# In the edge loop of a graph layer, a row gather waits for the sum of the tile five back instead of six back

### Which function is being tuned?

```python
sj, vj = xs[idx_j], xv[idx_j]                # gather a row of 512 per edge
h = softplus(f_ij @ Wf1 + bf1) - log(2)      # 20 -> 128
W = (h @ Wf2 + bf2) * rcut_ij[:, None]       # 128 -> 6 x 128
m_s, m_v = s2 * W[:, :2*F], v2 * W[:, 2*F:4*F, None]
agg = segment_sum(x_ij, idx_i, num_segments=n)
x = x + gnn(layernorm(x));  x = x + experts(layernorm(x))
```

### What was edited?

The row gather of tile t waits until TensorE has finished the sum of tile t-5 (before: t-6). The first wait is at tile 5 (before: tile 6). The ring keeps its six buffers, and every other wait stays.

```diff
 GRING = 6
+BEHIND = 5
@@ def gather_source(t):
-                    if t >= GRING:
-                        hold(pool, s_done, 2 * (t - GRING + 1), pool_passed)
+                    if t >= BEHIND:
+                        hold(pool, s_done, 2 * (t - BEHIND + 1), pool_passed)
                     nc.gpsimd.indirect_dma_start(
                         out=gath[:, t % GRING, :], out_offset=None, in_=table_d,
```

### Where does the old version spend its time?

The page is one execution under the profiler, slowest core; times in us unless marked ns, Lnnn a source line. Parts: engine busy times, 40 slices in busy tenths (PEclk is TensorE's granted clock), DMA queues, the critical chain, the costliest instruction groups (busy, mean ns, idle before and its releaser), DMA issues. The chain is left out here.

```text
span 1605.1 us, 26818 instructions
## 1 busy us (share of the span) xinstructions
PE 1391.3 (87%) x7203; PEld 782.7 (49%) x7203; DVE 1037.7 (65%) x2403; ACT 804.3 (50%) x2038; POOL 849.8 (53%) x923
## 2 busy tenths in 40 slices
PE   7887988888888888888888888888889789999997
PEld 2553444444444444444444444444457455555553
DVE  8996777777777777767777777777687632212110
ACT  7883555655566555555565555655565311111111
POOL 4675565666566665665566665666551033444411
PEclk9997999999999999999999999999999989999999
DMA  7324333333333333333333333333342525555541
GB/s 222 159 63 135 88 93 102 103 103 91 103 98 94 105 104 96 105 106 99 97 103 90 92 94 84 90 91 90 90 94 82 168 60 177 166 152 152 150 94 16
DMA packets 66656, 172.60 MB, mean 108 GB/s; under 512 B 15016, under 2 KB 23576, under 8 KB 65975
## 3 DMA queue, kind: packets, MB, share of 16 engines
q0 software_dynamic: 44208, 105.65, 24.8%
q1 hardware_dynamic: 22398, 66.38, 12.5%
HBM read 148.64 MB, written 18.08 MB: 104 GB/s over the span
## 5 line engine op out<-in xcount | busy, mean ns | idle before, releaser
L1169 PE MATMUL PS<-prod,oneh 128*64 128x256 f32 x2052 | 513.4, 392 | 131.3 <-DVE region_s L969 64.9
L560 POOL DMA_INDIRECT gath<-table_d,recs x342 | 323.2, 945 | 309.0 <-PE PS L1162 163.7
L1169 PEld LDWEIGHTS PS<-prod,oneh 128*64 128x64 f32 x2052 | 262.4, 139 | 368.5 <-issue 165.2
L1162 PE MATMUL PS<-prod,oneh 128*64 128x256 f32 x1368 | 378.1, 399 | 19.6 <-issue 18.2
L549 POOL DMA_INDIRECT recs<-rec_d,inv_i x342 | 323.0, 944 | 120.5 <-issue 106.9
L1150 PE MATMUL PS<-wf_sb,h_t 128*128 128x512 f32 x684 | 335.1, 613 | 4.9 <-issue 4.9
L957 DVE TENSOR_TENSOR prod<-PS,gath 128x768 f32<-128x768 f32 x342 | 323.9, 947 | 0.0
L722 ACT ACTIVATE oneh<-oneh,recs 128x64 f32<-128x64 f32 x1026 | 274.7, 336 | 85.1 <-DVE oneh L946 47.4
L955 DVE TENSOR_TENSOR prod<-PS,gath 128x256 f32<-128x256 f32 x342 | 143.6, 420 | 219.5 <-remote 110.6
L969 DVE TENSOR_TENSOR region_s<-region_s,PS 128x512 f32 x342 | 232.4, 680 | 33.2 <-issue 27.0
L729 ACT COPY PS<-c_rep 128x512 f32<-128x512 f32 x338 | 185.9, 581 | 108.1 <-DVE prod L957 84.3
(11 more groups left out here) (259 smaller groups left out, 1449.9 us busy)
## 6 DMA issues: line engine op xcount, KB each, us to landing
region_r<-wu SPq DMA_DIRECT2D x16, 512.0 KB
region_r<-wd SPq DMA_DIRECT2D x16, 512.0 KB
region_u<-wu SPq DMA_DIRECT2D x16, 512.0 KB
region_u<-wd SPq DMA_DIRECT2D x16, 512.0 KB, 6.6
recs<-rec_d,inv_i POOLq DMA_INDIRECT x342
gath<-table_d,recs POOLq DMA_INDIRECT x342
region_u<-rec_in SPq DMA_DIRECT2D x1, 5168.0 KB, 21.5
rec_d<-region_u SPq DMA_DIRECT2D x1, 5168.0 KB
```

Of the source, the lines that this page charges most:

```text
L560: nc.gpsimd.indirect_dma_start(out=gath[:, t % GRING, :], out_offset=None, in_=table_d, in_offset=bass.IndirectOffsetOnAxis(ap=recs[:, q % ...
L1162: return nc.tensor.matmul(PS[0:WIDE, bank, half * 2 * FDIM:(half + 1) * 2 * FDIM], oneh[:, slot, 0, :], prod[:, slot, 2 * half:2 * half + ...
L1169: return nc.tensor.matmul(to, oneh[:, slot, 1 + i, :], prod[:, slot, P_Q:P_B + i + 1:1 + i, :], start=i == 0, stop=i == 2, skip_group_chec ...
```

### What were the times without the change?

| | us |
|---|---|
| median of 3 runs (lowest, highest) | 1604.26 (1602.08, 1605.06) |
| the profiled execution's own time | 1606.88 |
| its span | 1605.1 |
| TensorE busy | 1391.3 (87%) |
| VectorE busy | 1037.7 (65%) |
| GpSimd busy | 849.8 (53%) |
| row gathers, L560: busy / idle before them | 323.2 / 309.0 |
| record gathers, L549: busy / idle before them | 323.0 / 120.5 |

### Did it help?

The kernel needs nearly the same time, 0.38% more.

The changed kernel takes 1610.46 us as the median of 11 runs (1608.53 to 1613.12); the kernel before, beside it, 1604.26 us (1599.71 to 1606.98). The ratio is 1.0038, 95% interval 1.0028 to 1.0048: slower by about 6 us. That is inside the forecast range of 1600 to 1611, by 0.5 us, and outside "within 0.2%", the outcome held likeliest.

The account below looks back on a forecast made before the run. The loop's chain (weights, products, sums) was taken to set about 12.4 us a quad, with GpSimd waiting once a quad for a sum. Changes summed to 0 us, giving 1604.5 us, range 1600 to 1611.

Parts of the forecast that it names:

- within 0.2%: Whole kernel: its time stays within 0.2% of the kernel before; chance 0.76.
- the change only shifts which tile each slot of GpSimd carries: GpSimd in the loop: the slot at 206.67 still opens with tile 12's sum but carries tile 17, not 18.
- a row would land 2.8 us ahead of its use: Row gathers: a row lands 3.3 us after issue, leaving 2.8 us before its products at the tightest place.
- Nothing on GpSimd moves in time ... the sum of changes is 0 us: Edge loop: GpSimd's slots and the chain of weights, products and sums keep their times; change 0 us.
- The way to the other side: Products: rows land 1 us late, once in each of 86 quads 1690 us, once in ten 1613; no separate chance.
- The chance of 0.17 for slower by over 0.2%: Whole kernel: the changed kernel is slower than the kernel before by over 0.2%; chance 0.17.

### Why was the prediction right and where it failed?

The change made the kernel 6.2 us slower (1604.26 to 1610.46 us). The forecast was 1604.5 us, with a range up to 1611. That the range still held the result is luck: it held it by 0.5 us, and not for the reason given.

The main cause, as far as the runs show it: once in 48 tiles GpSimd pauses ahead of one transfer. When the loop waits for the tile six back and does not slip, this costs nothing; waiting for the tile five back, the quad's wait ends right ahead of this transfer, and it idles 1.95 us in place of 0.30. Five such pauses lie in the loop, and 48 tiles with one take 149.9 us in place of 148.8. At a sixth place, 48 tiles ahead of the first pause, a gather idles 5.09 us in place of 2.75, and 48 tiles take 150.7 us in place of 148.7. That is 5 x 1.1 + 1.9 = 7.4 us, against a loop with six back that never slips. With four back, where two transfers stand between the wait and the paused one, the idle time fell to 0.54 us, 48 tiles with one took 148.2 us, and the kernel took 1604.06 us beside 1607.71 with five back on one chip.

How the pause reaches the loop: the change had brought each gather closer to its products, mostly 6 to 9 us ahead of them in place of 9 to 12. Behind a pause only 3.3 us are left, which is what a row takes to land. In the three traces of the change the products behind 14 of the 15 pauses wait 1.2 to 1.5 us for a row; in the two of six back no products do. But with two transfers more ahead of the loop only one of five pauses brought such a wait. So this path is likely, and not shown in full.

The 7.4 us are not the whole balance. The loop of the change started 1.1 to 2.9 us earlier, and the loop with six back slips at times, which cost 2.7 and 3.1 us in its two traces. The traced pairs differ by 0.8 and 3.5 us, the medians by 6.2, 3.0 and 5.1 us on three chips. How often the runs without a trace slip isn't known, so that 6.2 us stand so close to the sum is partly chance.

Point by point:

- That the change only shifts which tile each slot of GpSimd carries, while the slots keep their times: right for eleven quads of twelve. The ordinary quad takes 12.4 us in both, and the wait of 2.70 us stands at the same slot, now with tile 17 in place of 18. Only its time is 3.0 us earlier (203.71 for 206.67 us), as the loop starts earlier.
- That a row would land 2.8 us ahead of its use: right for the ordinary quad, measured 2.8 us (bytes until 207.0, products at 209.82). Behind a pause the slack was zero.
- "Nothing on GpSimd moves in time ... the sum of changes is 0 us": here it failed. It was read from one stretch of 13 us and taken to hold for 1060 us. Something that happens once in 150 us isn't in such a stretch, and before the change it cost nothing where the wait stood in its usual place. The steady loop lost 7.4 us, not 0.
- The way to the other side was put down to rows that land 1 us late, at 1613 us if once in ten quads, from weight loads on the same queues. Rows did come late (7 waits, 8.4 us), about once in twelve quads, so this rival was closer than the forecast itself. But what made them late was GpSimd's own pause, not the weight loads (which go by another queue, q1, than the gathers, q0, in the profile), and a late row alone isn't a loss: with four back they were twice as many (15 waits, 15.9 us) and the kernel was no slower.
- The chance of 0.17 for slower by over 0.2% was too low, for a change whose one known effect is to take slack away. That the loop would start 1.1 to 2.9 us earlier was not foreseen either.

Two limits of this. The loss differs by chip: a ratio of 1.0038 where the change was timed, 1.0017 (interval 0.9999 to 1.0035) and 1.0026 on two others. On a further one, where the kernel before took 1629.69 us and scattered by 20 us, five back with two idle transfers ahead of the loop took 0.9967 of its time; five back alone was not run there. And no repair shows the cause: hiding the pauses by one tile's wait in 48 removed them from the one trace taken (1604.59 us, the fastest of 12) but left the median at 1609.49 us, against 1608.41 of the change there. So the loss is shown by the stretches between waits and, less firmly, by four back. What the pause is stays open; it isn't the count of indirect transfers, for two more ahead of the loop left it at the same records.

### What carries over to other kernels?

When a stage is paced by one in-order issuer, look not only at whether the data come in time but at where the issuer's wait stands: a stall of 1.65 us right behind the wait cost the loop 1.1 us here, and the same place ahead of the wait cost nothing. Before a slack is called free, walk the whole loop for the rare event (list every idle time of the issuer over its usual value), not one period. And a single profiled pair can hide a difference of 6 us in 1600; compare equal stretches of the steady loop, and more than one run.

### What did the runs show of the hardware that was not expected?

- GpSimd paused at the same place in every 48 tiles, on every chip, ahead of the record transfers of tiles 108, 156, 204, 252 and 300, in each of the 34 cases in which the last wait of the quad stood at its second tile, 4q+1: 1.95 us of idle time where that quad waits five back (25 cases), 2.76 or 2.77 us where it waits six back (9 cases). With the wait at 4q+2 the same records idle 0.30 or 0.31 us, and with it at 4q in the four-back kernel 0.54 or 0.55.
- TensorE's counts reached the other engines late. In the kernel before, the matmuls that L707 waits for (L1141) end at 212.95 by the records, the ScalarE is idle from 213.73, and yet it starts at 218.19, within 0.1 us of VectorE's next product; GpSimd's next gather starts at 219.12. The ends of matmuls are modelled in the trace, so it may be that the matmuls themselves ended late.

```profile
211.90 1.05 PE L1141 MATMUL PS<-rec_t,wf_sb 128*128 128x128 f32 x8
```

```profile
218.19 0.69 ACT L707 ACTIVATE soft<-PS,b1col 128x512 f32<-128x512 f32 x1 [4.46 <-remote]
218.24 0.42 DVE L955 TENSOR_TENSOR prod<-PS,gath 128x256 f32<-128x256 f32 x1 [1.68 <-remote]
```

- The quads ran at 12.4 us as long as record transfers were issued, and at 9.5 to 9.7 us in the last three of the kernel before (products at 1185.14, 1194.66, 1204.23 and 1213.92), where the last record transfer starts at 1190.03 and GpSimd has only rows left. This suggests that the engine that writes the transfers paces the loop, although the profile has it 53% busy; it was not tested.
